# Softplus of the Mamba time step: one table function on ScalarE in place of |x|, max, exp, log and a sum

## The chip, the core and the metric

The kernel runs on one core of a Trainium2 chip. The metric is the time of one execution on the device in microseconds, the median of several runs. The engines are PE (TensorE, matrix multiplication), DVE (VectorE), ACT (ScalarE), POOL (GpSimd) and SP (SyncE, which here only issues DMAs).

## What is computed

Two layers on an input of 4 x 1024 tokens x 256 channels. Each layer adds the outputs of an attention-like part and a feed-forward part, both of the layer norm of its input. The part that the change touches is the selective state-space scan of the first layer:

```python
dt = jnp.einsum('bsh,rh->bsr', input, W_dt_in)
dt = jnp.einsum('bsr,hr->bsh', dt, W_dt_out) + b_dt_out
dt = jax.nn.softplus(dt)
A_disc = jnp.exp(A[None, None] * dt[..., None])
B_disc = dt[..., None] * B[:, :, None, :]
# scan over time: x = a_t * x + b_t * u_t ;  y = sum over 16 states of c_t * x, + D * u_t
```

Beside it stand a gated feed-forward part with ternary weights (256 to 1024 to 256), and in the second layer a linear attention and another gated feed-forward part (256 to 704 to 256).

## The kernel before, in words

Everything is channel-major: a tile has 128 channels on the partitions and 512 tokens in the free dimension. A batch of 1024 tokens has two halves (j = 0, 1), and the 256 channels are two chunks (c = 0, 1). The scan has 256 (channel, state) pairs of groups: a *unit* covers 32 channels x 4 states for 512 tokens, there are 32 units in a half, 64 in a batch (`UNITS`) and 256 in all.

A unit n takes these steps. ACT makes the decay exp(A dt) from the time step (`decay`, L618 to L635) into one of three PSUM banks (`RING`), two units ahead of the scan. POOL multiplies dt*u by B (`into_state`, L985) into one of four SBUF tiles, three units ahead. DVE runs the scan (L1187) and multiplies by C (L1201), and PE adds up the states (L1492). Decay and product read `dtb`, in which each of 32 channels is repeated on four partitions. SP fills it by DMA, once from `dt_sb` (the time step) and once from `dtu` (time step times input), L555 to L568; both copies count up the same semaphore, on which decay and product wait.

All else is woven between the units. The loop of each engine has 364 slots (`SLOTS`), and the lists at the head of the file (`A_...` for ACT, `G_...` for POOL, `V_...` for DVE, `P_...` for PE) give the slot in which each step of each batch is issued, relative to the batch's first unit. Negative numbers lie in the batch before. The order within an engine is fixed by them. Between engines only semaphores count.

The time step of one half is made so. PE projects to 64 + 32 rows (`low`) and then to 128 channels in the bank `pz` (`pre`, L1430), once for each chunk. ACT reads the bank twice (`softplus_parts`, L731: |x + b| into `dt_sb`, L739, and max(x + b, 0) into `dtu`, L740), at the slots `A_SP`. The second read frees the bank for PE (`pre_free`). At the slots `A_EXP` ACT makes exp(-|x|) for both chunks (L745), at `A_LN` log(1 + that) (L750). At the slots `G_STEP` POOL adds the two parts (L979, counting up `dt_sum`) and multiplies by the input (L982, `dt_done`), one chunk at each slot. SP waits for `dt_sum` to issue the copy from `dt_sb` and for `dt_done` to issue the one from `dtu`. Exp and tanh need one table of ACT and the logarithm needs another, so a table load stands before the first L750 of a half and before the next decay.

The first half of the first batch is made before the loop, out of the `xr` banks. ACT does |x|, exp and log (L845 to L847) between the sums of magnitudes of the ternary weights (L608, L614), and DVE does max(x + b, 0) (L1302) between quantising the first and the second weight matrix.

Of the kernel before, what the change touches and what calls it, by code (L numbers as in the profile page):

```python
# [59 lines left out]
def of(first, middle, last):  # L60

    return first, middle, middle, last
# [28 lines left out]
    (-17, -13, 17, 19))  # L91
A_EXP = of((-11, 16),
    (-12, 21),
    (-11, 21))
A_LN = of((-7, 24),
# [216 lines left out]
def two_layer_kernel(nc, x_tok, x_cm, small_in, w_up, w_gate, w_down, wq, wkv, bkv, wo, w1, w2, w3, out):  # L312
# [3 lines left out]
    with ExitStack() as ctx:  # L316
# [122 lines left out]
        pre_ps = sem("pre_ps"); pre_free = sem("pre_free")  # L439
        sp_abs = sem("sp_abs"); sp_exp = sem("sp_exp"); sp_parts = sem("sp_parts")  # L440
        dt_sum = sem("dt_sum"); dt_done = sem("dt_done")
# [157 lines left out]
        def _(act):  # L599
# [130 lines left out]

            def softplus_parts(b, j, c):  # L731
                k = 2 * j + c
                act.wait_ge(pre_ps, 4 * b + k + 1)
                if b or j:

                    for q in range(NQ):
                        slot, loaded = dtb_slot(b - (j == 0), 2 * (1 - j) + c, q)
                        act.wait_ge(dtb_in[slot], loaded)
                nc.scalar.activation(dt_sb[:, c, :], pz[:, :], ACT.Abs, bias=cols[:, 0, c:c + 1]).then_inc(sp_abs, 1)  # L739
                nc.scalar.activation(dtu[:, c, :], pz[:, :], ACT.Relu, bias=cols[:, 0, c:c + 1]).then_inc(pre_free, 1)  # L740

            def softplus_exp(b, j):
                for c in range(KC):
                    act.wait_ge(sp_abs, 4 * b + 2 * j + c + 1)
                    nc.scalar.activation(dt_sb[:, c, :], dt_sb[:, c, :], ACT.Exp, scale=-1.0).then_inc(sp_exp, 1)  # L745

            def softplus_ln(b, j):
                for c in range(KC):
                    act.wait_ge(sp_exp, 4 * b + 2 * j + c + 1)
                    nc.scalar.activation(dt_sb[:, c, :], dt_sb[:, c, :], ACT.Ln, bias=1.0).then_inc(sp_parts, 1)  # L750

# [91 lines left out]
            for c in range(KC):  # L843
                act.wait_ge(pre_ps, c + 1)
                nc.scalar.activation(dt_sb[:, c, :], xr[:, 1 + c, :], ACT.Abs, bias=cols[:, 0, c:c + 1]).then_inc(sp_abs, 1)  # L845
            softplus_exp(0, 0)
            softplus_ln(0, 0)  # L847
            magnitudes0(2, 0)
# [5 lines left out]
            act.wait_ge(setup_dve, 1)  # L854
            act.wait_ge(pre_free, 2)
            for n in range(LEAD):
                decay(n)
            seed_y(0, 0)
            for n in range(SLOTS):
# [44 lines left out]
                for p in range(4):  # L904
                    for b in due(n, A_SQUARE0, p):
                        squares0(b, p // 2, p % 2)
                    for b in due(n, A_NORM0, p):
                        normalise0(b, p // 2, p % 2)
                    for b in due(n, A_PARTS0, p):
                        parts0(b, p // 2, p % 2)  # L910
                    for b in due(n, A_SP, p):
                        softplus_parts(b, p // 2, p % 2)
                for j in range(NJ):
                    for b in due(n, A_LOW, j):
                        low(b, j)
                    for b in due(n, A_EXP, j):
                        softplus_exp(b, j)
                    for b in due(n, A_LN, j):
                        softplus_ln(b, j)


        @block.gpsimd
        def _(pool):
# [52 lines left out]
            def time_step(b, j, c):  # L976
                k = 2 * j + c
                pool.wait_ge(sp_parts, 4 * b + k + 1)
                nc.gpsimd.tensor_tensor(out=dt_sb[:, c, :], in0=dt_sb[:, c, :], in1=dtu[:, c, :], op=ALU.add)\  # L979
                    .then_inc(dt_sum, 1)  # L980
                pool.wait_ge(dt_sum, 4 * b + k + 1)
                nc.gpsimd.tensor_tensor(out=dtu[:, c, :], in0=dt_sb[:, c, :], in1=xs0[:, j, c, :], op=ALU.mult)\  # L982
                    .then_inc(dt_done, 1)
# [81 lines left out]
            low_part0(0, 0, 1)  # L1065
            pool.wait_ge(pre_free, 2)
            time_step(0, 0, 0)
# [38 lines left out]
        def _(dve):  # L1106
# [192 lines left out]
            quantise0(0)  # L1299
            for c in range(KC):  # L1300
                dve.wait_ge(sp_abs, c + 1)
                nc.vector.tensor_scalar(dtu[:, c, :], xr[:, 1 + c, :], cols[:, 0, c:c + 1], 0.0, ALU.add, ALU.max)\  # L1302
                    .then_inc(pre_free, 1)
            quantise0(1)
# [40 lines left out]
        def _(pe):  # L1345
# [23 lines left out]
            def z_free(name, b, n):  # L1369
                if Z_BEFORE[name, b, n] is not None:  # L1370
# [3 lines left out]
                    elif what == "low":  # L1374
                        pe.wait_ge(low_sb, 2 * m + k + 1)
                    elif what == "pre":
                        pe.wait_ge(pre_free, 4 * m + k + 1)
                    elif what == "down":
                        pe.wait_ge(x2_done, 4 * m + k + 1)
                    elif what == "dens":  # L1380
                        pe.wait_ge(den_read, 2 * m + k + 1)
                    elif k == 0:
                        pe.wait_ge(kv_kept, m + 1)
                    else:
                        pe.wait_ge(ksum_done, m + 1)
# [378 lines left out]
```

## Time and profile before

| | |
|---|---|
| median of 3 runs | 784.89 us |
| lowest, highest | 782.34, 785.0 us |
| the profiled execution | 783.38 us |
| its span, first to last instruction | 781.8 us |
| busy: PE, DVE, POOL, ACT | 679.9, 640.1, 586.5, 581.4 us |
| mean granted TensorE clock | 0.962 |

All views are of the profiled execution. Busy times are of the engine's own instructions; the granted clock is a share of full speed, where 1.0 is 2.4 GHz and 0.5 is 1.2 GHz. The chain that ended last is followed back from the last instruction, at each step to what released it. "issue" is time in which an engine waited for nothing that the profile shows.

### The profile page before, as it was taken

How to read it: one execution, taken by the hardware profiler on the slowest of the kernel's cores; microseconds unless marked ns; L12 is line 12 of the kernel's file. 1: busy time of each engine (PE TensorE's matmuls, PEld its weight loads, DVE VectorE, ACT ScalarE, POOL GpSimd, SP SyncE). 2: the span in 40 equal slices, each digit the busy share in tenths (PEclk: the TensorE clock that was granted, in tenths of full speed). 3: DMA queues.
4: the chain of work that ended last, by engine and by line, in shares of the span. 5: the costliest groups of instructions: out<-in, count | busy, mean ns of one | idle time of the engine just before them, and what ended most of it. 6: DMA issues, size and time to landing. Idle time of an engine off the chain costs nothing.

```text
span 781.8 us, 11044 instructions
## 1 busy us (share of the span) xinstructions
PE 679.9 (87%) x3066; PEld 296.4 (38%) x3066; DVE 640.1 (82%) x836; ACT 581.4 (74%) x1289; POOL 586.5 (75%) x539
## 2 busy tenths in 40 slices
PE   4437559688979899999989999999899999898998
PEld 2111113224424444435424454334335543353573
DVE  3999798999888988889989998889899999972131
ACT  4775676698999965788999875898999747665630
POOL 2577698999879895797979896888988985943231
PEclk9997568889999999999999999999999999999999
DMA  9742246144424250536342524335141615000001
GB/s 323 194 135 59 80 106 137 30 137 104 111 47 111 58 140 19 127 90 150 79 93 74 132 57 92 102 92 151 28 112 55 162 30 132 15 13 1 1 1 54
DMA packets 40770, 71.04 MB, mean 91 GB/s; under 512 B 3907, under 2 KB 10374, under 8 KB 40710
## 3 DMA queue, kind: packets, MB, share of 16 engines
q1 hardware_dynamic: 38406, 66.15, 33.9%
q10 hardware_dynamic: 2304, 4.20, 1.4%
q8 instruction: 25, 0.41, 0.2%
q14 instruction: 35, 0.29, 0.1%
HBM read 32.06 MB, written 4.72 MB: 47 GB/s over the span
## 4 chain that ended last, share of the span: by engine, by line
PE 48%; ACT 19%; issue 12%; DVE 10%; POOL 9%; DMA 1%; ACTq 0%; DVEq 0%; SPq 0%; POOLq 0%
PE pa L1410 13%; POOL b_ring L995 5%; DVE xr L1187 4%; PE y L1492 4%; PE pz L1511 3%; PE px L1624 3%; PE px L1547 3%; PE pz L1507 2%; PE px L1620 2%; PE px L1544 2%; PE pz L1565 2%; ACT junk L686 2%; ACT xr L634 2%; DVE prod L1201 2%; PE px L1597 1%
## 5 line engine op out<-in xcount | busy, mean ns | idle before, releaser
L995 POOL TENSOR_TENSOR b_ring<-dtb,bc 128x512 f32<-128x512 f32 x256 | 323.9, 1280 | 39.3 <-DVE xr L1187 28.5
L634 ACT ACTIVATE xr<-dtb,small 128x512 f32<-128x512 f32 x256 | 176.4, 691 | 38.7 <-DVE prod L1201 29.9
L1187 DVE TENSOR_TENSOR_SCAN xr<-xr,carry,b_ring 128x512 f32<-128x512 f32 x128 | 163.9, 1281 | 13.1 <-ACT xr L634 12.9
L1187 DVE TENSOR_TENSOR_SCAN xr<-xr,b_ring 128x512 f32<-128x512 f32 x128 | 156.6, 1224 | 20.9 <-ACT xr L634 14.6
L1201 DVE TENSOR_TENSOR prod<-xr,bc 128x512 f32<-128x512 f32 x256 | 172.5, 674 | 0.8 <-PE y L1492 0.7
L1410 PE MATMUL pa<-wide,q_w 128*128 128x512 f16 (+1 forms) x384 | 98.1, 388 | 9.4 <-ACT th L668 3.1
L1014 POOL TENSOR_TENSOR hid_raw<-th,hid_raw 128x512 f16<-128x512 f32 (+1 forms) x48 | 55.4, 1157 | 42.2 <-ACT hid_raw L672 42.1
L1492 PE MATMUL y<-prod,small 128*32 128x512 f32 x512 | 74.6, 657 | 6.1 <-DVE prod L1201 6.1
L1410 PE MATMUL pa<-xh,q_up 128*128 128x512 f16 x128 | 51.9, 405 | 25.9 <-DVE th L1207 23.3
L1008 POOL TENSOR_TENSOR hid<-th,hid 128x512 f16<-128x512 f32 x48 | 55.6, 1159 | 23.6 <-ACT hid L659 23.6
L1221 DVE SCALAR_TENSOR_TENSOR th<-th,pa 128x512 f32<-128x512 f32 (+1 forms) x48 | 32.6, 679 | 39.8 <-ACT th L668 20.3
L1410 PEld LDWEIGHTS pa<-wide,q_w 128*128 128x128 f16 (+1 forms) x384 | 35.4, 102 | 72.1 <-issue 35.7
L643 ACT ACTIVATE th<-pa,scale_sb 128x512 f32<-128x512 f32 x64 | 43.3, 676 | 22.8 <-PE pa L1410 22.8
L1410 PE MATMUL pa<-xh,q_gate 128*128 128x512 f16 x128 | 53.1, 415 | 7.5 <-ACT hid L654 4.7
L668 ACT ACTIVATE th<-pa 128x512 f32<-128x512 f32 (+1 forms) x48 | 28.2, 587 | 37.0 <-PE pa L1410 30.3
L1410 PE MATMUL pa<-xl,q_gate 128*128 128x512 f16 x128 | 52.6, 411 | 0.0
L1410 PE MATMUL pa<-xl,q_up 128*128 128x512 f16 x128 | 51.8, 405 | 0.0
L1207 DVE SCALAR_TENSOR_TENSOR th<-th,pa 128x512 f32<-128x512 f32 x64 | 43.2, 676 | 6.7 <-ACT th L643 6.5
L1511 PE MATMUL pz<-hid,q_down 128*128 128x512 f16 x192 | 44.1, 379 | 0.8 <-DVE xc L1236 0.7
L1214 DVE TENSOR_TENSOR th<-th,pa 128x512 f32<-128x512 f32 x48 | 32.6, 679 | 6.7 <-PE pa L1410 6.3
L1624 PE MATMUL px<-hid_raw,q_w 128*128 128x512 f16 x156 | 37.1, 379 | 0.0
L1565 PEld LDWEIGHTS pz<-vx,k_all 128*128 128x128 f32 x256 | 32.4, 191 | 10.3 <-issue 6.1
(199 smaller groups left out, 1254.2 us busy)
## 6 DMA issues: line engine op xcount, KB each, us to landing
bc<-bc_scratch SPq DMA_DIRECT2D x64, 256.0 KB, 3.1
dtb<-dt_sb SPq DMA_DIRECT2D x64, 256.0 KB, 4.3
dtb<-dtu SPq DMA_DIRECT2D x64, 256.0 KB, 4.8
xtok<-in_x_tok SPq DMA_DIRECT2D x8, 512.0 KB, 5.7
xc<-in_x_cm SPq DMA_DIRECT2D x8, 512.0 KB, 6.4
out_cm<-xc ACTq DMA_DIRECT2D x16, 256.0 KB, 2.1
wide<-in_w SPq DMA_DIRECT2D x2, 704.0 KB, 12.0
hid_raw<-in_w_up SPq DMA_DIRECT2D x1, 1024.0 KB, 7.8
```

What stands on the lines that cost most here:

```text
L634: nc.scalar.activation(xr[:, n % RING, :], dtb[:, 0, slot, :], ACT.Exp, scale=a_neg[:, k:k + 1]).then_inc(a_done, 1)
L643: nc.scalar.activation(th0[:, s % 2, :], pa[:, 0, :], ACT.Tanh, scale=scale_sb[:, 0, 0:1])\
L995: nc.gpsimd.tensor_tensor(out=b_ring[:, n % BRING, :], in0=dtb[:, 1, slot, :], in1=bc[:, 0, nb, :], op=ALU.mult).then_inc(b_done, 1)
L1008: nc.gpsimd.tensor_tensor(out=hid0[:, slot0(s), 1, :], in0=th0[:, s % 2, :], in1=hid0[:, slot0(s), 0, :], op=ALU.subtract).then_inc(lo0_do ...
L1014: nc.gpsimd.tensor_tensor(out=hid1[0:rows, s, 1, :], in0=th1[0:rows, s % 2, :], in1=hid1[0:rows, s, 0, :], op=ALU.subtract).then_inc(lo1_d ...
L1187: nc.vector.tensor_tensor_scan(out=bank, data0=bank, data1=b_ring[:, n % BRING, :], initial=carry[:, v:v + 1] if j else 0.0, op0=ALU.mult, ...
L1201: nc.vector.tensor_tensor(out=prod[:, n % PROD, :], in0=xr[:, n % RING, :], in1=bc[:, 1, nb, :], op=ALU.mult).then_inc(prod_done, 1)
L1410: last = mm(bank[0:rows, :], w[:, k, f * P:f * P + rows], part[k], start=(n == 0), stop=(n == 2 * KC - 1))
L1492: last = mm(y[q * CB:(q + 1) * CB, :], reduce_w, prod[:, (4 * g + q) % PROD, :], start=False, stop=(g % 4 == 3), tile_position=(0, q * CB))
L1511: last = mm(pz[:, :], q_down[:, i, cut], hid0[:, slot0(s), w, :], start=(i == 0 and w == 0), stop=False)
L1565: last = mm(kv_cols[c], k_all[:, term, t % 2, c * P:(c + 1) * P], vx[:, t % 2, c, :], start=False, stop=(t % (NT // 2) == NT // 2 - 1 and ...
L1624: last = mm(bank[:, :], q_w3[0:rows, f, c * P:(c + 1) * P], hid1[0:rows, j * FT1 + f, w, :], start=False, stop=(f == FT1 - 1 and w == 1))
```

## The change

ACT makes the time step from its biased input with the function Softplus. In the loop `step_inputs` adds the bias and frees the bank with one Identity pass at the slots `A_SP`, and `softplus` does the rest at `A_LN`, in place, and counts up `dt_sum`. `A_EXP` is gone, as are POOL's sum and its wait. Before the loop Softplus reads the bank itself, with the bias, and DVE's two passes are gone. The waits of PE for the bank follow: `pre_free` counts two fewer, since the first two passes no longer count it up.

```diff
-            def softplus_parts(b, j, c):
+            def step_inputs(b, j, c):
...
-                nc.scalar.activation(dt_sb[:, c, :], pz[:, :], ACT.Abs, bias=cols[:, 0, c:c + 1]).then_inc(sp_abs, 1)
-                nc.scalar.activation(dtu[:, c, :], pz[:, :], ACT.Relu, bias=cols[:, 0, c:c + 1]).then_inc(pre_free, 1)
-
-            def softplus_exp(b, j):
+                nc.scalar.activation(dt_sb[:, c, :], pz[:, :], ACT.Identity, bias=cols[:, 0, c:c + 1]).then_inc(pre_free, 1)
+
+            def softplus(b, j):
                 for c in range(KC):
-                    act.wait_ge(sp_abs, 4 * b + 2 * j + c + 1)
-                    nc.scalar.activation(dt_sb[:, c, :], dt_sb[:, c, :], ACT.Exp, scale=-1.0).then_inc(sp_exp, 1)
-
-            def softplus_ln(b, j):
-                for c in range(KC):
-                    act.wait_ge(sp_exp, 4 * b + 2 * j + c + 1)
-                    nc.scalar.activation(dt_sb[:, c, :], dt_sb[:, c, :], ACT.Ln, bias=1.0).then_inc(sp_parts, 1)
+                    act.wait_ge(pre_free, 4 * b + 2 * j + c - 1)
+                    nc.scalar.activation(dt_sb[:, c, :], dt_sb[:, c, :], ACT.Softplus).then_inc(dt_sum, 1)
...
                 act.wait_ge(pre_ps, c + 1)
-                nc.scalar.activation(dt_sb[:, c, :], xr[:, 1 + c, :], ACT.Abs, bias=cols[:, 0, c:c + 1]).then_inc(sp_abs, 1)
-            softplus_exp(0, 0)
-            softplus_ln(0, 0)
+                nc.scalar.activation(dt_sb[:, c, :], xr[:, 1 + c, :], ACT.Softplus, bias=cols[:, 0, c:c + 1]).then_inc(dt_sum, 1)
...
             def time_step(b, j, c):
                 k = 2 * j + c
-                pool.wait_ge(sp_parts, 4 * b + k + 1)
-                nc.gpsimd.tensor_tensor(out=dt_sb[:, c, :], in0=dt_sb[:, c, :], in1=dtu[:, c, :], op=ALU.add)\
-                    .then_inc(dt_sum, 1)
                 pool.wait_ge(dt_sum, 4 * b + k + 1)
...
             quantise0(0)
-            for c in range(KC):
-                dve.wait_ge(sp_abs, c + 1)
-                nc.vector.tensor_scalar(dtu[:, c, :], xr[:, 1 + c, :], cols[:, 0, c:c + 1], 0.0, ALU.add, ALU.max)\
-                    .then_inc(pre_free, 1)
             quantise0(1)
...
                     elif what == "pre":
-                        pe.wait_ge(pre_free, 4 * m + k + 1)
+                        if m or k >= 2:
+                            pe.wait_ge(pre_free, 4 * m + k - 1)
+                        else:
+                            pe.wait_ge(dt_sum, k + 1)
```

## Rows read from the trace of the kernel before

**Rows 1.** The page, part 1: busy time, share of the span, instructions.
```profile
PE 679.9 (87%) x3066; PEld 296.4 (38%) x3066; DVE 640.1 (82%) x836; ACT 581.4 (74%) x1289; POOL 586.5 (75%) x539
```
**Rows 2.** The page, part 4: the chain that ended last, by engine.
```profile
PE 48%; ACT 19%; issue 12%; DVE 10%; POOL 9%; DMA 1%; ACTq 0%; DVEq 0%; SPq 0%; POOLq 0%
```
**Rows 3.** Windows: length, busy time (instructions) by engine, granted clock, DMA.
```profile
36.40:128.00 91.60, 53.20 (x165) 14.43 (x166) 81.61 (x98) 61.06 (x142) 69.91 (x60) 0.78 0.43 108
128.00:217.00 89.00, 75.59 (x343) 29.75 (x342) 82.90 (x101) 72.49 (x159) 82.91 (x82) 0.94 0.38 93
...
305.00:393.00 88.00, 85.24 (x402) 37.70 (x396) 78.95 (x97) 73.64 (x168) 75.38 (x69) 1.00 0.41 100
...
569.00:657.00 88.00, 86.49 (x433) 40.76 (x431) 82.74 (x113) 66.16 (x140) 72.92 (x61) 1.00 0.42 100
```
**Rows 4.** Groups of ACT: line, operation, tiles, count, busy us, mean ns, idle before.
```profile
L750 ACT ACT_TABLE_LOAD x8 | 10.3, 1283 | 0.1
L634 ACT ACT_TABLE_LOAD x8 | 10.3, 1283 | 0.9 <-DMA dtb<-dtu 0.8
...
L740 ACT ACTIVATE dtu<-pz,small 128x512 f32<-128x512 f32 x14 | 9.6, 683 | 0.0
...
L739 ACT ACTIVATE dt_sb<-pz,small 128x512 f32<-128x512 f32 x14 | 9.5, 677 | 2.4 <-PE pz L1433 2.2
...
L750 ACT ACTIVATE dt_sb<-dt_sb 128x512 f32<-128x512 f32 x16 | 9.2, 621 | 0.1
L745 ACT ACTIVATE dt_sb<-dt_sb 128x512 f32<-128x512 f32 x16 | 9.1, 621 | 0.0
```
**Rows 5.** Groups of POOL, the sum of the two parts; columns as above.
```profile
L979 POOL TENSOR_TENSOR dt_sb<-dt_sb,dtu 128x512 f32<-128x512 f32 x16 | 21.1, 1316 | 20.2 <-ACT dt_sb L750 20.2
```
**Rows 6.** Timeline before the loop: start us, duration us, instruction, [idle before].
```profile
19.30 0.69 ACT L845 ACTIVATE dt_sb<-xr,small 128x512 f32<-128x512 f32 x1
...
20.81 1.01 PE L1633 MATMUL y<-mag,otok 128*128 128x1 f32 x4
...
21.32 1.41 DVE L1302 TENSOR_SCALAR dtu<-xr,small 128x512 f32<-128x512 f32 x2
...
23.08 1.29 DVE L1136 TENSOR_SCALAR k_all<-hid_raw,scale_sb 128x2048 f16<-128x2048 f32 x1
...
26.77 2.13 POOL L982 TENSOR_TENSOR dtu<-dt_sb,xs 128x512 f32<-128x512 f32 x1
...
28.50 0.16 DVE L1126 TENSOR_SCALAR scale_sb<-y 128x1 f32<-128x1 f32 x1 [0.72 <-PE y L1633]
...
28.94 2.28 DVE L1136 TENSOR_SCALAR k_all<-hid_raw,scale_sb 128x2048 f16<-128x2048 f32 x1
```
**Rows 7.** Pieces of the chain from the first scan on: start us, us, what.
```profile
36.40 1.23 DVE xr L1187
...
82.37 0.59 ACT dtu L740
...
91.25 1.14 ACT dt_sb L745 x2
...
106.02 1.14 ACT L750
...
257.83 0.62 ACT dt_sb L745
...
332.99 0.48 ACT dtu L740
...
426.52 1.04 ACT dt_sb L745 x2
```
**Rows 8.** Timeline of DVE: the scans behind two of these pieces and a block.
```profile
93.20 1.23 DVE L1187 TENSOR_TENSOR_SCAN xr<-xr,b_ring 128x512 f32<-128x512 f32 x1 [2.36 <-ACT xr L634]
...
110.56 1.23 DVE L1187 TENSOR_TENSOR_SCAN xr<-xr,b_ring 128x512 f32<-128x512 f32 x1 [1.13 <-ACT xr L634]
...
428.38 1.23 DVE L1187 TENSOR_TENSOR_SCAN xr<-xr,b_ring 128x512 f32<-128x512 f32 x1 [0.87 <-ACT xr L634]
```

More of the change, by code:

```diff
@@ L91 @@
     (-17, -13, 17, 19))
-A_EXP = of((-11, 16),
-    (-12, 21),
-    (-11, 21))
 A_LN = of((-7, 24),
@@ L439, in two_layer_kernel @@
         pre_ps = sem("pre_ps"); pre_free = sem("pre_free")
-        sp_abs = sem("sp_abs"); sp_exp = sem("sp_exp"); sp_parts = sem("sp_parts")
         dt_sum = sem("dt_sum"); dt_done = sem("dt_done")
@@ L854, in _ @@
             act.wait_ge(setup_dve, 1)
-            act.wait_ge(pre_free, 2)
             for n in range(LEAD):
@@ L911, in _ @@
                     for b in due(n, A_SP, p):
-                        softplus_parts(b, p // 2, p % 2)
+                        step_inputs(b, p // 2, p % 2)
                 for j in range(NJ):
@@ L915, in _ @@
                         low(b, j)
-                    for b in due(n, A_EXP, j):
-                        softplus_exp(b, j)
                     for b in due(n, A_LN, j):
-                        softplus_ln(b, j)
+                        softplus(b, j)
         @block.gpsimd
@@ L1065, in _ @@
             low_part0(0, 0, 1)
-            pool.wait_ge(pre_free, 2)
             time_step(0, 0, 0)
```

## The prediction, made before the change was run

> **What bounds the kernel now.** I read five views in this order: the page's busy times, the chain by engine, the windows, the groups of ACT's instructions, and the chain piece by piece around each time step.
>
> The page [rows 1] shows no engine near its full span: PE 680 us of 781.8, DVE 640, POOL 587, ACT 581. The chain that ended last [rows 2] is 48% PE, 19% ACT, 10% DVE and 9% POOL, so a microsecond taken from ACT is not a microsecond of the span. ACT is busy for 74% of the span and 19% is on the chain: about a quarter of what it does decides anything.
>
> The windows [rows 3] say where. From 36 to 128 us DVE is busy for 81.61 of 91.60 us and ACT for 61.06. TensorE's granted clock averages 0.78 there, between its levels of 2.4 and 1.2 GHz. From 128 to 217 us DVE and POOL are both at 93%. From 305 to 393 us PE is busy for 85.24 of 88.00, and from 569 to 657 us for 86.49 of 88.00. Whatever ACT gives back there, PE leaves 2.8 and 1.5 us to be gained. The early stretches are where a saving can pass.
>
> **What the change removes.** The time step is made eight times (four batches, two halves). In seven of them ACT now issues two Abs, two Relu, two Exp, a table load and two Ln, and the next decay has to load its own table back [rows 4]. Afterwards it issues two Identity in place of Abs, a load, two Softplus in place of Ln, and the load back. A half loses two Relu and two Exp: 2 x 683 + 2 x 621 ns = 2.6 us, over seven halves 18.3 us. The first half loses two Exp and two Ln of 621 ns and gives its Abs passes of 0.69 us [rows 6] to Softplus: 2.5 us. ACT should fall by 20.7 us, to about 560.7.
>
> POOL loses 16 sums of 1316 ns [rows 5], 21.1 us, to about 565.4. DVE loses the two passes at the start that took 1.41 us together [rows 6]. No DMA and no PE work is added or removed.
>
> Softplus itself is in no row. Its nearest rows are Ln and Exp over the same tile at 621 ns each, and Abs and Relu with a bias at 677 and 683 [rows 4]. I take 0.62 us, or 0.69 with the bias, since four functions over this tile differ by no more than the bias does. The bounds are a pass of this length with no table load at all, and two loads with two passes. Both are rivals below.
>
> **What waits move.** SP issues the copies of the time step to the decay's tile once the time step is made. This signal now comes from ACT's Softplus and not POOL's sum, so about 1.3 us sooner. For the second 128 channels it comes a long way ahead, but the copy of the product still waits for POOL, and each decay waits for both copies. SP's order is the same and nothing is queued behind a new wait: I cost it at zero. The cover is that second copy. Without it a decay could start 1.3 us sooner, but DVE rather than the copies holds the ring. The PSUM bank of the time step comes free after one ACT pass in place of two, about 0.6 us sooner. PE uses this once: its second projection waited behind the Relu at 82.37 us [rows 7]. POOL stood 20.2 us waiting for the Ln [rows 5]. The loop's waits stay, since Softplus comes at the Ln's place. What shrinks is the work behind them, by one sum in each pair.
>
> **The sum, by what stands on the chain.**
>
> At the start, the chain runs through ACT's magnitude passes and PE's small sum to DVE's thresholds at 28.50, for which DVE had waited 0.72 us. ACT's passes come 3.0 us sooner: four passes go, 2.5 us, and the load moves to 19.30, into the wait for the second projection. PE's sum then releases DVE near 25.5. DVE is late next. PE had the sum for the second matrix at 21.8, but DVE read it behind its two passes, at 22.7 [rows 6]. It can start 0.8 us sooner, be free at 27.0 in place of 27.8, and so begin the third matrix 1.5 us sooner. Against it, POOL's products now move from 26.8 into DVE's passes at 23. The same pass over 2048 columns took 1.29 us there and 2.28 at 28.94, while POOL worked [rows 6]. One such slowdown is 0.99. The later passes may be freed of theirs, or not, so I take half of one: 1.5 - 0.5 = **1.0 us**, bounds -0.5 (two slowdowns) and 1.5. The first scan stood at 36.40 [rows 7].
>
> At the first half-step of the loop, Relu (0.59) and the two Exp (1.14) stand on the chain at 82.37 and 91.25 [rows 7]. The scan behind them had waited 2.36 us for ACT [rows 8], so both fit in: **1.7 us**.
>
> At 257.83, one Exp, 0.62 on the chain: **0.6 us**. The other one stands there partly as issue time and I leave it out.
>
> At 426.52, two Exp, 1.04 on the chain, but the scan behind had waited only 0.87 [rows 8], and DVE and PE had no gap before it. **0.9 us**. The Relus of this half also stand on the chain, yet DVE worked without a pause beside them: nothing.
>
> At 332.99, a Relu of 0.48, and one like it 168 us later. Both lead into PE's fullest stretches: nothing, at most 1.0.
>
> POOL: none of the removed sums is a piece of the chain. POOL's 9% of the chain against its 75% busy would make 21.1 us worth 2.5 at most. The stretch where it is 93% busy holds two sums, so I take half of one: **0.6 us**.
>
> The block of load, two Ln and load stays as long as it was. It stands on the chain at 106.02 and at two more halves.
>
> Sum: 1.0 + 1.7 + 0.6 + 0.9 + 0.6 = 4.8 us. The profiled execution took 783.38 us and would take 778.6. The median of the three runs is 784.89, 1.5 above, which gives **780.1 us**, 0.6% faster. A measurement of this kernel can tell about 0.5% (3.9 us) from no change, so the forecast stands close to that line.
>
> **The rivals.**
>
> *The gain stays in the gaps.* Two or three engines are nearly full at once. Where a Relu or Exp leaves the chain, DVE or PE may be a few tenths behind it. For it: PE's 97 and 98% [rows 3] and DVE without a pause at 412 to 427 us. Against: the 2.36 us wait at 93.20. Only the start remains, then, and perhaps the first term: 1 to 2 us, 783.4.
>
> *Softplus lies in the table of Exp and tanh.* Then the change also removes all 16 loads of 1283 ns [rows 4], which it does not say. On the chain these stand six times in three halves (1.14 and 0.93 at 106 us, 1.28 and 1.28, 1.28 and 0.36), 6.3 us: 780.1 - 6.3 = 773.8. For it: nothing here shows which functions lie together, except that Abs and Relu need no load beside Exp, and Ln does. Against: Ln, the nearest in kind, lies apart.
>
> *Slower: Softplus is not one pass.* If it takes two tables and two passes, each half pays 1.28 + 2 x 0.62 = 2.52 us more. The place is the block between two decays. Behind it the scan had waited for ACT in five of the seven halves (1.13 us at 110.56, the least 0.40), so the ring is already empty there and the extra passes through: 5 x 2.52 = 12.6. The time would be 784.89 - 4.8 + 12.6 = 792.7. It turns the sign from 4.8 / 5 = 0.96 us more in a half, a Softplus pass of 1.10 us. Against it: the Ln of this kernel is 16 passes and 8 loads [rows 4]: one pass to a tile, one load to a pair of tiles.
>
> The Trainium skill (ScalarE: Activation LUTs, "Same chain, other wiring") says that a multipass function is two table sets and two full ACTIVATEs over one output, and names Ln. By that rule, were Softplus made so, the time would be this rival's. The Ln rows do not show it.
>
> **The numbers.** Forecast 0.50, its own spread 776 to 782.5. Gaps 0.25. One table 0.10. Two passes 0.07. 0.08 is left for an order that falls otherwise, either way, such as a stretch more or less at TensorE's lower level. The range is 773 to 786: it takes in the forecast, the gaps and the one table, and leaves out two passes and most of the rest, some 0.15. Faster by over 0.5% (under 781.0): three quarters of the forecast, the one table and a little of the rest, 0.53. Slower by over 0.5% (above 788.8): two passes and part of the rest, 0.10. Within: 0.37.
>
> **What would show it.** Right: Softplus passes near 0.62 us (0.69 at the start), 17 table loads in all as before, ACT near 561 and POOL near 565 us busy, the first scan near 35.5 in place of 36.40, and the wait of 2.36 before the scan at about 93 us shrunk below 1. Wrong: loads gone (one table), Softplus above 1.1 us or more than one load each (two passes), PE's windows from 305 us on just as long and DVE's waits for ACT no less (gaps), or a mean granted clock well off 0.96.

## The result and the profile after

Five executions of each kernel gave a median of 777.24 us for the changed one (775.64 to 779.94) and 784.48 us for the one before: a ratio of 0.992, 95% interval 0.990 to 0.994. That is 7.2 us faster, where 4.8 were forecast. The same file, run again beside later experiments, gave 774.41 us and a ratio of 0.988 (0.986 to 0.991). Two measurements of one program thus lie 3 us apart, and this is the grain of what follows. Two executions of the experiments, 844.32 us (e5, the profiled one) and 969.93 us (e6), were in a slower state at a mean granted clock of 0.82 and 0.68; the ratios leave them out, and of e5 no profile is used.

The page of the changed kernel, busy times and the chain by engine [rows 1, 2]:

```profile
PE 676.4 (87%) x3066; PEld 297.5 (38%) x3066; DVE 637.5 (82%) x834; ACT 566.0 (73%) x1257; POOL 565.8 (73%) x523
...
PE 46%; ACT 17%; issue 13%; POOL 10%; DVE 9%; DMA 2%; SPq 1%; DVEq 0%; ACTq 0%; POOLq 0%
```

POOL is where the forecast had it (565.4). ACT fell by 15.4 us, not 20.7. The groups of ACT [rows 4] show that nothing is missing:

```profile
L735 ACT ACTIVATE dt_sb<-pz,small 128x512 f32<-128x512 f32 x14 | 9.5, 679 | 2.4 <-PE pz L1413 2.2
L740 ACT ACT_TABLE_LOAD x7 | 9.0, 1283 | 0.1
L630 ACT ACT_TABLE_LOAD x7 | 9.0, 1283 | 0.1
...
L740 ACT ACTIVATE dt_sb<-dt_sb 128x512 f32<-128x512 f32 x14 | 8.0, 621 | 0.1
...
L597 ACT ACT_TABLE_LOAD x1 | 1.3, 1283 | 0.7 <-PEq L1737 0.7
...
L835 ACT ACT_TABLE_LOAD x1 | 1.3, 1283 | 0.0
...
L604 ACT ACT_TABLE_LOAD x1 | 1.3, 1283 | 0.0
...
L835 ACT ACTIVATE dt_sb<-xr,small 128x512 f32<-128x512 f32 x2 | 1.3, 684 | 0.0
```

A Softplus pass takes 621 ns, like Ln, and there are 17 loads, as before. The passes of the step took 38.8 us in the groups before (two Abs of 0.69 with them) and take 18.8 now. The busy time fell by less because passes that follow one another overlap by some 0.1 us: two Exp of 0.62 covered 1.14 us together [rows 7]. A sum of durations is not what an engine gets back: its overlaps with the neighbours go too.

The timeline before the loop, answering to [rows 6]:

```profile
19.11 1.28 ACT L835 ACT_TABLE_LOAD   x1
...
20.41 1.27 ACT L835 ACTIVATE dt_sb<-xr,small 128x512 f32<-128x512 f32 x2
...
21.17 3.48 POOL L964 TENSOR_TENSOR dtu<-dt_sb,xs 128x512 f32<-128x512 f32 x2 [5.93 <-ACT dt_sb L835]
...
21.69 1.28 ACT L604 ACT_TABLE_LOAD   x1
...
22.20 1.32 DVE L1117 TENSOR_SCALAR k_all<-hid_raw,scale_sb 128x2048 f16<-128x2048 f32 x1
...
23.43 2.30 DVE L1120 TENSOR_SCALAR th<-hid_raw,scale_sb 128x2048 f16<-128x2048 f32 x1
...
27.47 1.29 DVE L1117 TENSOR_SCALAR k_all<-hid_raw,scale_sb 128x2048 f16<-128x2048 f32 x1
...
28.67 1.28 DVE L1120 TENSOR_SCALAR th<-hid_raw,scale_sb 128x2048 f16<-128x2048 f32 x1
...
29.48 1.59 POOL L977 TENSOR_TENSOR b_ring<-dtb,bc 128x512 f32<-128x512 f32 x1 [4.83 <-DMA dtb<-dtu]
...
32.91 1.23 DVE L1168 TENSOR_TENSOR_SCAN xr<-xr,b_ring 128x512 f32<-128x512 f32 x1
```

The first scan stands at 32.91 in place of 36.40: 3.5 us, about half of the gain, before the loop begins. DVE's first pass over the third matrix takes 1.29 us at 27.47, where it had taken 2.28 beside POOL at 28.94. POOL is now done with its products at 24.7 and waits 4.83 us for the first copy, just while DVE quantises.

The scan that had waited 2.36 us for ACT [rows 8] and its three forerunners, from DVE's timeline, without any wait now:

```profile
79.13 1.22 DVE L1168 TENSOR_TENSOR_SCAN xr<-xr,b_ring 128x512 f32<-128x512 f32 x1
...
82.64 1.23 DVE L1168 TENSOR_TENSOR_SCAN xr<-xr,b_ring 128x512 f32<-128x512 f32 x1
...
84.37 1.22 DVE L1168 TENSOR_TENSOR_SCAN xr<-xr,b_ring 128x512 f32<-128x512 f32 x1
...
86.08 1.22 DVE L1168 TENSOR_TENSOR_SCAN xr<-xr,b_ring 128x512 f32<-128x512 f32 x1
```

How the rest adds up is best read from when each scan starts. For one profiled execution each, the start of the scan of a unit, less that of the kernel before (us):

```
unit  before  after  again  e1     e2     e4     e6     e7     e8     e10    e11    e12
   0   36.40   -3.5   -3.3   -3.4    0.6   -3.4   -3.4   -3.2   -3.4   -3.4   -3.7   -3.0
  16   83.01   -3.9   -6.0   -3.7   -2.7   -2.7   -2.2   -2.7   -3.9   -2.9   -3.2   -2.3
  24  103.00   -6.8   -8.6   -3.9   -5.3   -5.2   -4.3   -5.2   -6.8   -5.6   -6.1   -3.9
  48  161.58   -7.0   -8.9   -4.1   -5.6   -7.0   -4.6   -5.2   -4.3   -4.8   -5.7   -5.1
  56  178.00   -4.6   -6.5   -4.0   -5.6   -6.3   -2.2   -2.4   -4.4   -2.4   -5.1   -2.6
  80  239.11   -4.3   -6.3   -4.1   -5.6   -6.6   -2.2   -2.4   -0.4   -1.3   -2.5   -2.4
  88  259.25   -3.0   -5.0   -4.0   -5.8   -4.9   -0.9   -0.9   -0.6   -1.5   -2.5    1.2
  96  280.14   -3.7   -5.6   -4.0   -6.5   -5.7   -1.6   -1.5    2.4   -1.1   -2.0    0.4
 112  328.27   -3.6   -5.5   -4.3   -6.7   -5.9   -1.8   -1.8    2.1   -1.3   -2.2    0.2
 120  348.21   -4.2   -6.0   -4.3   -7.3   -6.5   -1.8   -2.3    1.6   -1.8   -2.7    0.8
 144  410.19   -4.2   -6.0   -4.3   -7.3   -6.5   -1.8   -2.3    3.5   -1.2    1.6    0.0
 152  428.38   -5.2   -7.0   -4.3   -8.3   -7.5   -2.7   -3.3    2.5   -2.2    0.6    1.6
 160  450.19   -5.8   -7.6   -4.3   -8.9   -4.7   -2.0   -3.9    4.7   -1.5    7.2    9.5
 176  496.50   -6.2   -7.9   -4.3   -9.3   -4.7   -2.0   -4.3    4.7   -1.5    7.2    9.5
 184  516.20   -6.7   -8.5   -4.3   -9.8   -5.3   -2.0   -4.9    4.1   -2.1    6.6   10.5
 216  596.29   -7.2   -8.9   -4.3  -10.9   -6.3   -3.1   -5.9    6.1   -2.5   10.5   10.9
 224  617.43   -6.1   -7.9   -4.3   -9.8   -4.3   -2.0   -4.9    9.6   -0.4   18.4   19.4
 255  700.79   -6.1   -7.8   -4.2   -9.8   -4.3   -2.0   -4.9    9.6   -0.4   18.5   19.4
```

In the column "after", by differences taken before rounding, the loop gains 2.9 us between units 16 and 24, 0.6 from 88 to 96, 0.6 from 112 to 120, 1.6 from 144 to 160 and 0.6 from 176 to 184. It loses 2.4 from 48 to 56, 1.3 from 80 to 88 and 1.0 from 216 to 224. The timeline of PE and the windows of the changed kernel show what PE did at the first loss:

```profile
161.20 2.08 PE L1524 MATMUL px<-wkv_sb,wide 128*128 128x512 f32 x2
...
167.21 1.02 PE L1524 MATMUL px<-wkv_sb,wide 128*128 128x512 f32 x2
```

```profile
140.00:160.00 20.00, 13.70 (x53) 5.39 (x50) 16.82 (x21) 16.62 (x39) 19.65 (x21) 0.76 0.55 135
160.00:180.00 20.00, 20.00 (x80) 7.32 (x78) 18.22 (x22) 14.73 (x27) 16.62 (x15) 0.88 0.22 58
```

One pair of products takes 2.08 us and the next of its kind 1.02: PE was at its lower level (1.2 GHz) for a part of 160 to 180 us, while it was busy without a pause. The kernel before did that work, 7 us later, at a granted clock of 1.00. In the clock record of the changed kernel this stretch at the lower level lasts from 154.7 to 165.0 us. In before, e1, e2 and e8 the corresponding one ends within 1 us of the scan of unit 48, and none of them loses anything up to unit 56. In the changed kernel, its repetition, e3, e6, e7 and e10 it reaches 10 us or more past that scan, and all of these lose 2.4 us or more. e4, in which it ends 6 us past, loses 0.7. (In e12 it ends 5 us past and 2.5 are lost; why is not shown.)

The second loss is at 241 us. DVE waits there for PE, which had been at the lower level from 229.8 to 233.2 us and had worked without a pause since. The row of the changed kernel, and that of the kernel before:

```profile
243.36 0.69 DVE L1202 SCALAR_TENSOR_TENSOR th<-th,pa 128x512 f32<-128x512 f32 x1 [1.97 <-PE pa L1390]
```

```profile
246.30 0.69 DVE L1221 SCALAR_TENSOR_TENSOR th<-th,pa 128x512 f32<-128x512 f32 x1 [0.74 <-PE pa L1410]
```

Before, e1 and e2 have no stretch at the lower level between 165 and 430 us, and lose nothing here. A third stretch, 560.9 to 564.3 us, costs 0.7 at unit 206.

The clock also gives something. The kernel before was at the lower level from 438.6 to 442.1 us, the changed one was not. The same eight products, before and after:

```profile
438.00 2.97 PE L1410 MATMUL pa<-wide,q_w 128*128 128x512 f16 x8
```

```profile
433.51 1.89 PE L1390 MATMUL pa<-wide,q_w 128*128 128x512 f16 x8
```

From the scan of unit 157 to that of 159 the kernel before takes 6.8 us, and so do e1 (6.8), e4 (6.5) and e6 (6.6), which have that stretch too. The changed kernel, its repetition, e2, e3 and e7 have none there and take 5.2. So 1.3 of the 1.6 us from 144 to 160 are the clock's: e4, without the Relus and the Exp but with that stretch, lacks them.

The loss of 1.0 at the end undoes a gain: at unit 216 a wait of the scan of 1.08 us is gone, and two units later a wait for ACT has grown from 0.23 to 1.27. The changed kernel makes the gain, and in its profiled execution PE's clock takes some 3 us of it back on balance (2.4, 1.3 and 0.7 less 1.3). The second profiled execution loses the same amounts in the same three places. Why the lower level falls where it does stays open.

### The profile page after: what moved, and what is told of

It reads as the page before. It is cut to its first block, busy times and chain, and to the rows that moved or that the text cites. A ratio compares the mean times of both kernels' runs of the same rounds, so it can differ in the third digit from the quotient of the medians.

```text
span 775.4 us, 10992 instructions
## 1 busy us (share of the span) xinstructions
PE 676.4 (87%) x3066; PEld 297.5 (38%) x3066; DVE 637.5 (82%) x834; ACT 566.0 (73%) x1257; POOL 565.8 (73%) x523
## 4 chain that ended last, share of the span: by engine, by line
PE 46%; ACT 17%; issue 13%; POOL 10%; DVE 9%; DMA 2%; SPq 1%; DVEq 0%; ACTq 0%; POOLq 0%
PE pa L1390 12%; DVE xr L1168 5%; POOL b_ring L977 4%; PE y L1472 3%; PE px L1604 3%; PE pz L1491 3%; PE px L1527 3%; ACT junk L682 2%; PE px L1524 2%; PE px L1600 2%; PE pz L1487 2%; ACT xr L630 2%; DVE prod L1182 2%; PE pz L1545 2%; PE pz L1566 2%
## 5 line engine op out<-in xcount | busy, mean ns | idle before, releaser
L1168 DVE TENSOR_TENSOR_SCAN xr<-xr,carry,b_ring 128x512 f32<-128x512 f32 x128 | 163.9, 1281 | 12.2 <-ACT xr L630 10.2
L1390 PE MATMUL pa<-wide,q_w 128*128 128x512 f16 (+1 forms) x384 | 96.1, 382 | 9.4 <-ACT th L664 3.1
```

The source lines that it names most:

```text
L1168: nc.vector.tensor_tensor_scan(out=bank, data0=bank, data1=b_ring[:, n % BRING, :], initial=carry[:, v:v + 1] if j else 0.0, op0=ALU.mult, ...
L1390: last = mm(bank[0:rows, :], w[:, k, f * P:f * P + rows], part[k], start=(n == 0), stop=(n == 2 * KC - 1))
```

## The experiments

Each was run beside the kernel before on the same chip: e1 to e4 on one, e5 to e8 on a second and e9 to e12 on a third. So the ratios compare better than the medians. Medians, ratios and 95% intervals:

| | median us | ratio to before | interval |
|---|---|---|---|
| changed kernel | 777.24 | 0.992 | 0.990 to 0.994 |
| changed kernel, again (e9) | 774.41 | 0.988 | 0.986 to 0.991 |
| e1 start only | 780.02 | 0.996 | 0.994 to 0.998 |
| e2 loop only | 778.00 | 0.993 | 0.990 to 0.995 |
| e3 POOL busy at the start | 779.24 | 0.994 | 0.991 to 0.997 |
| e4 Exp table, no loads | 779.11 | 0.993 | 0.991 to 0.996 |
| e5 Exp put back | 777.74 | 0.994 | 0.992 to 0.997 |
| e6 Relu put back | 780.00 | 0.994 | 0.991 to 0.996 |
| e7 POOL's sum put back | 776.09 | 0.992 | 0.989 to 0.994 |
| e8 two passes, one load more | 795.22 | 1.016 | 1.014 to 1.019 |
| e10 two passes more | 781.46 | 0.997 | 0.995 to 0.999 |
| e11 Softplus two slots earlier | 801.51 | 1.023 | 1.020 to 1.025 |
| e12 Softplus from the bank | 796.31 | 1.016 | 1.013 to 1.018 |

**e1, the start alone, and e2, the loop alone.** e1 is the kernel before with Softplus ahead of the loop, without DVE's two passes and POOL's first two sums. e2 is the reverse.

```diff
 e1, against the kernel before
-                nc.scalar.activation(dt_sb[:, c, :], xr[:, 1 + c, :], ACT.Abs, bias=cols[:, 0, c:c + 1]).then_inc(sp_abs, 1)
-            softplus_exp(0, 0)
-            softplus_ln(0, 0)
+                nc.scalar.activation(dt_sb[:, c, :], xr[:, 1 + c, :], ACT.Softplus, bias=cols[:, 0, c:c + 1]).then_inc(dt_sum, 1)
...
+                if b or j:
...
 e2, against the changed kernel
-                nc.scalar.activation(dt_sb[:, c, :], xr[:, 1 + c, :], ACT.Softplus, bias=cols[:, 0, c:c + 1]).then_inc(dt_sum, 1)
+                nc.scalar.activation(dt_sb[:, c, :], xr[:, 1 + c, :], ACT.Abs, bias=cols[:, 0, c:c + 1]).then_inc(sp_abs, 1)
...
```

> Only the part before the loop is changed, the loop is that of the kernel before. The theory that half of the gain is made before the first scan: the first scan stands near 32.9 us as in the changed kernel (36.40 before), and the time is 3 to 3.5 us below before, near 781. The rival, that DVE or PE takes the start's gain back in the first half: under 1.5 us below before. The forecast had put this part at 1.0 us.

> Only the loop is changed, the start is that of the kernel before. If the parts add up, it is the other half: first scan at 36.4, time about 3.5 to 4 us below before (781). If the loop's share depends on the start (the stretches at TensorE's lower level fall elsewhere), it is anything between 0 and 6 us below. The wait of 2.36 us before the 20th scan should be gone in either case.

e1 is 0.996, 3.2 us, and its column holds -3.4 to -4.3 from the first unit to the last: what the start gives is kept. e2 is 0.993, 5.9 us, more than the 3.5 to 4 expected, and its wait of 2.36 us is gone. Its profiled execution gains 10.4 us from the first unit to the last with nothing lost at units 48 to 56 and 80 to 88, but that execution was the fastest of twelve (773.78 to 782.55 us). The parts sum to 9 us and together give 6.3 in the first measurement and 9.3 in the second. They add up within what two measurements of one program differ by.

**e3, POOL kept busy at the start.** Three products on POOL, into tiles that nothing has used yet, in the time in which it waits for the first copy. Not shown here: DVE waits for them at the loop's fifth slot, behind the first scan.

```diff
             time_step(0, 0, 1)
+            for n in range(3):
+                nc.gpsimd.tensor_tensor(out=prod[:, 3 + n, :], in0=xs0[:, 0, 0, :], in1=xs0[:, 0, 1, :], op=ALU.mult)\
+                    .then_inc(busy, 1)
```

> The changed kernel with three more products on POOL before the loop, in the 4.8 us in which it waited for the first copy; their result is not used. If DVE's passes over the third weight matrix are fast there because POOL stands still, they go back from 1.29 and 1.28 us towards 2.28 and 2.22, and the first scan comes 1.5 to 2.5 us later (34.5 to 35.5) though POOL had the time to spare. If the gain of the start is only ACT's and DVE's removed passes, those DVE passes stay at 1.29 and the first scan stays near 32.9, or moves by what POOL is late.

Its timeline, DVE and POOL:

```profile
24.23 6.67 POOL L1052 TENSOR_TENSOR prod<-xs 128x512 f32<-128x512 f32 x3
...
28.04 1.73 DVE L1121 TENSOR_SCALAR k_all<-hid_raw,scale_sb 128x2048 f16<-128x2048 f32 x1
...
29.70 2.28 DVE L1124 TENSOR_SCALAR th<-hid_raw,scale_sb 128x2048 f16<-128x2048 f32 x1
...
30.86 3.91 POOL L978 TENSOR_TENSOR b_ring<-dtb,bc 128x512 f32<-128x512 f32 x2
...
33.58 2.01 DVE L1127 TENSOR_TENSOR q_down<-th,k_all 128x1536 f16<-128x1536 f16 x1
...
37.09 1.23 DVE L1172 TENSOR_TENSOR_SCAN xr<-xr,b_ring 128x512 f32<-128x512 f32 x1
```

DVE's passes are back at up to 2.28 us, POOL's three products take 2.2 us each in place of 1.3, and the first scan comes at 37.09, 4.2 us after that of the changed kernel. POOL's first real product is only 1.4 us late. The difference is DVE, slowed while POOL works. The median rose by 2.0 us against the changed kernel's first measurement and by 4.8 against its second; the two can't tell whether the whole 4.2 came through.

The Trainium skill (SBUF — State Buffer, "Who interferes with whom") says that VectorE, in a perf mode that uses two ports, contends with GpSimd for the pair of ports that they share, and that whichever of the two issues first holds the pair for the whole instruction. The rows agree that the two slow each other, 1.29 us with POOL at rest and up to 2.28 beside it; which of them held the ports they do not show.

**e4, no table load.** Exp in the place of Softplus, so the time step is exp(x): this leaves out the softplus and keeps the pass.

```diff
-                    nc.scalar.activation(dt_sb[:, c, :], dt_sb[:, c, :], ACT.Softplus).then_inc(dt_sum, 1)
+                    nc.scalar.activation(dt_sb[:, c, :], dt_sb[:, c, :], ACT.Exp).then_inc(dt_sum, 1)
```

> The changed kernel with Exp in the place of Softplus, so that the time step is exp(x) and not its softplus, and every table load after the first goes. It measures what the loads are worth, the rival of the one table. By the chain before, which had them six times in three halves, 6.3 us below the changed kernel (771). If the passes behind are held by DVE and PE instead, 1 to 3 us below (775). A pass of Exp is as long as one of Softplus, 0.62 us, so that only the loads differ: ACT's busy time falls by 16 x 1.28 = 20.5 us.

Its busy times from the page; the wait of DVE for ACT (us in all, count, longest); and one row of DVE's timeline, at the key-value matrices of the third batch. Then the scan behind the loop's first block, in the changed kernel and in e4:

```profile
PE 678.3 (87%) x3066; PEld 297.1 (38%) x3066; DVE 638.8 (82%) x834; ACT 545.7 (70%) x1241; POOL 564.9 (73%) x523
```

```profile
DVE xr L1168 <- ACT xr L630: 22.6, 26, 3.1
```

```profile
598.48 1.62 DVE L1233 SCALAR_TENSOR_TENSOR kvx<-v_bias_sb,ksum,kvx 128x128 f32<-128x128 f32 x2
```

```profile
103.79 1.23 DVE L1168 TENSOR_TENSOR_SCAN xr<-xr,b_ring 128x512 f32<-128x512 f32 x1 [1.13 <-ACT xr L630]
```

```profile
104.14 1.22 DVE L1168 TENSOR_TENSOR_SCAN xr<-xr,b_ring 128x512 f32<-128x512 f32 x1
```

ACT's busy time is 20.3 us below that of the changed kernel, and the time is not: 779.11 against 777.24 and 774.41. The 6.3 us that the forecast had read from the chain for this rival do not show in the total. In places they do: the waits of 1.13 and 0.54 us behind the loop's first two blocks are gone, and between units 24 and 48 the column e4 gains 1.8 us where that of the changed kernel gains 0.2. Behind two later blocks 0.6 us are gained in the same way and returned within the half. In all, DVE waits as long for ACT as with the loads, 22.6 us against 22.5.

What takes the gain back is mostly one place. In two batches the pair of small DVE operations at L1233 takes 2.68 and 1.62 us in place of 0.61. In the changed kernel POOL stands still at those points, waiting 1.83 and 3.08 us for Softplus; here Exp is done earlier and POOL works, and DVE is slowed as at the start. Between units 144 and 224 the column e4 loses 2.2 us where that of the changed kernel gains 1.9. Of these 4.1 us the two pairs make 3.1, and the rest is less than the 1.3 that PE's stretch at the lower level cost above (here 433.7 to 437.1 us).

**e5, e6 and e7: each removed part put back**, with a result that is overwritten.

```diff
 e5, at the old slots of the exponential
+                    nc.scalar.activation(dtu[:, c, :], dt_sb[:, c, :], ACT.Exp)
 e6, second read of the bank
-                nc.scalar.activation(dt_sb[:, c, :], pz[:, :], ACT.Identity, bias=cols[:, 0, c:c + 1]).then_inc(pre_free, 1)
+                nc.scalar.activation(dt_sb[:, c, :], pz[:, :], ACT.Identity, bias=cols[:, 0, c:c + 1])
+                nc.scalar.activation(dtu[:, c, :], pz[:, :], ACT.Relu, bias=cols[:, 0, c:c + 1]).then_inc(pre_free, 1)
 e7, in time_step, in the loop
+                    nc.gpsimd.tensor_tensor(out=dtu[:, c, :], in0=dt_sb[:, c, :], in1=xs0[:, j, c, :], op=ALU.add)\
+                        .then_inc(extra, 1)
```

> The changed kernel with the two Exp of each half put back on ACT at their old slots, their result overwritten by POOL's product; 14 passes, 8.7 us of ACT. By the forecast's sum they are 1.1 + 0.6 + 0.9 = 2.7 us of the gain: time 2 to 3 us above the changed kernel, and in the profile the unit times lose 1.1 us between units 16 and 24, 0.6 between 80 and 96 and 0.9 between 144 and 160. If TensorE's clock decides more than that, the executions spread by as much as that sum and the medians are within 1 us.

> The changed kernel with the second read of the bank (Relu) put back, which also frees the bank one pass later; 14 passes, 9.6 us of ACT. The forecast gave these 0.6 us at the first half-step and nothing later: 0.5 to 1 us above the changed kernel. If the Relus that stood on the chain at 333, 413, 417 and 501 us count as well, 2.5 us.

> The changed kernel with an addition of the same size put back on POOL ahead of each product in the loop, its result overwritten; 14 passes, 17.9 us of POOL. The signal for the copies of the time step stays ACT's. The forecast gave the sums 0.6 us, at most 2.5. Expected: within 1 us of the changed kernel. If POOL is the bound from 128 to 217 us, the unit times lose 1.3 to 2.6 us between units 32 and 72.

The times of all three lie within 3 us of the changed kernel's first measurement and can't be told from it. Against its second, e5 and e6 are 3 and 6 us slower, so the times leave open what the Exp and the Relus are worth. Since e5 has no profile of use, the Exp's share rests on the columns alone: the 0.6 from 88 to 96 stands in e6, with the Relus back, and in e7, with the sums back, so it is the Exp's.

e6's column says more of the Relus. With them back, the 0.6 us from unit 112 to 120, the 0.6 from 176 to 184 and another 0.4 from 160 to 176 are gone (all 0.0), and the gain from 16 to 24 is 2.1 and not 2.9. So the Relus at 333 and 501 us were worth what they stood for on the chain, and the forecast had put them at nothing. e7 keeps all of these (0.6, 0.6, 0.4, 2.5): 14 sums on POOL, 17.9 us of it, are worth nothing that can be seen.

**e8 and e10: the block made longer.** e8 puts two Ln passes ahead of the Softplus pair, which brings a load of their own table; e10 puts two Softplus passes there, without a load.

```diff
                     act.wait_ge(pre_free, 4 * b + 2 * j + c - 1)
+                    nc.scalar.activation(dtu[:, c, :], dt_sb[:, c, :], ACT.Ln, scale=0.0, bias=1.0)
+                for c in range(KC):
                     nc.scalar.activation(dt_sb[:, c, :], dt_sb[:, c, :], ACT.Softplus).then_inc(dt_sum, 1)
```

> The changed kernel with two Ln passes ahead of the two Softplus of each half in the loop, their result overwritten, so that the block between two decays holds two more passes (1.24 us) and, if Ln and Softplus lie in different tables, one more load (1.28 us). It prices the rival of two tables and two passes. By the forecast each half passes it on in five of seven: 5 x 2.52 = 12.6 us above the changed kernel (790). Since taking the loads out gave nothing, the theory now is that the stretches are held by PE and DVE with some slack for ACT: then 2 to 6 us, and most of it in the halves in which a scan already waited for ACT behind the block.

> The changed kernel with two more Softplus passes in each block of the loop, their result overwritten: 14 passes of 0.62 us, 8.7 us of ACT, without another load. Two Ln passes and a load (17.7 us) had cost 18. If the block passes every microsecond on, 8.7 us above the changed kernel (786). If there is slack for one part of it and only the load used it up, 3 to 5 us (781).

DVE's waits for ACT in e8 and its scan behind the block of the third half, which in the changed kernel had waited 0.54 us:

```profile
DVE xr L1170 <- ACT xr L630: 42.0, 32, 3.6
```

```profile
183.18 1.29 DVE L1170 TENSOR_TENSOR_SCAN xr<-xr,carry,b_ring 128x512 f32<-128x512 f32 x1 [2.98 <-ACT xr L630]
```

e8 adds 17.7 us to the loop's blocks and takes 18 us more than the changed kernel (21 more than its second measurement). The wait of 0.54 became 2.98, the added 2.52 almost whole. e10 adds 8.7 us of durations, of which 7.4 are busy time of ACT (573.4 us against 566.0), as passes overlap; it takes 4.2 us more than the first measurement and 7.1 more than the second, which ran beside it. So the block passes on nearly all that is added to it. It gives back much less when 2.56 us are taken out of it (e4): a scan that had waited 1.13 or 0.54 us for it can gain no more than that, and where POOL comes sooner with it, it meets DVE.

**e11, Softplus two slots earlier**, and **e12, the second chunk straight from the bank**, the two tries at a faster version.

```diff
 e11
-A_LN = of((-7, 24),
-    (-8, 25),
-    (-8, 25))
+A_LN = of((-9, 22),
+    (-10, 23),
+    (-10, 23))
 e12, in step_inputs; A_LN is not used
+                nc.scalar.activation(dt_sb[:, 0, :], dt_sb[:, 0, :], ACT.Softplus).then_inc(dt_sum, 1)
+                nc.scalar.activation(dt_sb[:, c, :], pz[:, :], ACT.Softplus, bias=cols[:, 0, c:c + 1])\
+                    .then_inc(dt_sum, 1)
```

> The changed kernel once more, unchanged, on one chip with the three below. It shows how far executions of one program lie apart: 777 us in the median, a spread of some 4 us that goes with where TensorE's lower level falls.

> The changed kernel with the Softplus of each half two slots earlier on ACT. POOL's wait of 11.5 us for it should go to under 3. If that wait is worth something, 1 to 3 us below the changed kernel. If it is idle time off the path, as the sums on POOL were, nothing, and the block only falls on other neighbours: within 2 us either way.

> The changed kernel with the Softplus of the second chunk read from the bank with its bias, and that of the first just ahead of it, at the second chunk's slot: seven Identity passes less (4.7 us of ACT), the block of load, two Softplus and load four to nine slots sooner. The bank is held 2 us longer. If ACT's passes outside the block are worth a third of their length, as Exp and Relu were, 1.5 us below the changed kernel. If the longer hold of the bank or the new neighbours of the block decide, 0 to 5 us above.

Both were far outside what was expected. POOL's wait for Softplus in the loop is gone in e11, and it is 24 us slower than the changed kernel's first measurement. Rows of its timelines of ACT and DVE, and the scan of the same unit in the changed kernel:

```profile
610.74 1.28 ACT L740 ACT_TABLE_LOAD   x1
612.03 1.15 ACT L740 ACTIVATE dt_sb<-dt_sb 128x512 f32<-128x512 f32 x2
```

```profile
615.28 1.23 DVE L1168 TENSOR_TENSOR_SCAN xr<-xr,b_ring 128x512 f32<-128x512 f32 x1 [5.00 <-ACT xr L630]
```

```profile
593.92 1.23 DVE L1168 TENSOR_TENSOR_SCAN xr<-xr,b_ring 128x512 f32<-128x512 f32 x1 [1.27 <-ACT xr L630]
```

This scan already waited 1.27 us for its decay. With the block put ahead of that decay, it waits 5.00. The profile of the changed kernel shows the place as a bad one beforehand: its scan had nothing to spare for a block of 3.7 us. In all, DVE's waits for ACT in its scans are 36.6 us, 14 more than in the changed kernel. PE was at the lower level from 438.7 to 449.0 us and from 619.6 to 626.5, where the changed kernel has no such stretch; how much of the other 10 us that explains is not shown.

Of the 26 us that e12's profiled span is longer (801.1 against 775.4), 9 are at one line of DVE, in two batches. The first of the two, in POOL's timeline and in DVE's:

```profile
437.32 1.26 POOL L964 TENSOR_TENSOR dtu<-dt_sb,xs 128x512 f32<-128x512 f32 x1
438.56 1.25 POOL L977 TENSOR_TENSOR b_ring<-dtb,bc 128x512 f32<-128x512 f32 x1
439.78 1.14 POOL L996 TENSOR_TENSOR hid_raw<-th,hid_raw 128x512 f16<-128x512 f32 x1
440.88 1.25 POOL L1003 TENSOR_TENSOR wide<-wide,q_min 128x512 f32<-128x512 f32 x1
442.10 1.14 POOL L953 TENSOR_TENSOR xl<-xs,xh 128x512 f16<-128x512 f32 x1
```

```profile
437.77 5.89 DVE L1233 SCALAR_TENSOR_TENSOR kvx<-v_bias_sb,ksum,kvx 128x128 f32<-128x128 f32 x2
```

Two DVE operations over 128 columns, 0.61 us together in all batches of the changed kernel, last from 437.77 to 443.66 (the first takes 5.63 us, the second 0.34). That is as long as POOL goes from one instruction to the next without a gap, and they end 0.4 us after POOL's last. In the third batch the pair takes another 4.5 us. In the changed kernel POOL waits for Softplus at both places. That POOL is the cause is read from this coincidence, here and in e4, four times in all; no run varied it alone. The other 17 us are not accounted for in full: PE was at the lower level for 10.2 us at each of the two places, and the profiled execution was the slowest of seven (795.55 to 802.75). No version was found that beats the changed kernel.

## Why the prediction was right, and where its terms were off

The direction held and the time lies in the range, but the sum's terms for the start, the first half-step, the Exp pair and POOL were mis-sized, the Relus and the clock were missing from it, and the prices of two rivals were off. That the total came near is in part luck: the terms that were too small by 5 us (2.5, 1.2 and 1.5) stand against two that were too large by 1.3 and a clock that took 3 back.

*The start, 1.0 us with bounds -0.5 and 1.5.* It gave 3.5 (in e1, which has only this, the median fell by 3.2). The step that failed is "the later passes may be freed of theirs, or not, so I take half of one". DVE began the third matrix at 27.03, 1.5 us sooner, as forecast; the other 2.0 lie behind that. The later passes were freed of nearly all: POOL's two sums were gone and its next work waited for a copy, so that DVE's passes over the third matrix ran almost alone: DVE's work on it took 5.5 us (27.0 to 32.5) in place of 7.5. The bound should have included all of them: that POOL's products slow DVE's passes stood in the rows, and e3 shows that POOL's rest sets the length of these passes.

*The first half-step, 1.7 us.* It gave 2.9 (2.5 to 2.9 in the other runs with one pass), against 2.1 in e6, so that 0.4 to 0.8 hangs on the Relu (one execution each); the forecast had 0.6 for it. The wait of 2.36 us went whole, as its row said it could.

*The Exp at 257, 0.6 us,* gave 0.6.

*The Exp pair at 426, 0.9 us.* The wait of 0.87 us before the scan of unit 152 went, and the scan came 1.0 sooner. But it was no lasting gain. Two units later the scan waits 0.63 us for ACT and another two later 0.31, where it had not waited before, and by unit 157 nothing is left:

```profile
427.32 1.23 DVE L1168 TENSOR_TENSOR_SCAN xr<-xr,b_ring 128x512 f32<-128x512 f32 x1 [0.63 <-ACT xr L630]
```

What comes then, 1.6 us at unit 159, is the clock's but for 0.3. The forecast's cap was the wait of one scan; it did not ask whether the scans behind it would wait instead.

*The Relus at 333 and 501, nothing.* 0.6 each, by e6, and 0.4 more between units 160 and 176. PE's windows of 97 and 98% do not say that no piece ahead of them counts: they stood on the chain, and the chain was right.

*POOL, 0.6 us.* Nothing, by e7. A share of the chain that belongs to other instructions of the engine is no argument for these.

*Not in the sum.* PE's clock took some 3 us on balance in the profiled execution (mean granted clock 0.949, before 0.962). It was named only as an order that falls otherwise.

*The rivals.* "The gain stays in the gaps" did not happen. Softplus does not lie in the table of Exp: the loads are 17, as before. That rival was priced at 6.3 us; e4, which leaves the loads out, gains some 2 us up to unit 60 by it and nothing that can be seen in the total. Only the loads' own span on the chain was counted, and not what is late behind it. Softplus is one pass, as forecast. Two passes were priced at 12.6 us and cost 18 or more: nearly the whole added length (17.7 us over seven halves, by e8) comes through, not that of five halves.

## What to carry to other kernels

A piece of the chain is worth its length only if what stands behind it had waited, and only if the scans behind that do not wait in its place: the wait of 2.36 us foretold a lasting gain, while the one of 0.87 came back two and four scans later. An addition passes on nearly whole where the engine has no slack; a shortening is capped by the wait behind it. So price lengthening and shortening apart, each by an experiment. And before taking work from one of two engines that slow each other, ask what the other does in the time that comes free: at the start of this kernel POOL's rest was worth more than the removed instructions, and elsewhere, as far as the coincidences in e4 and e12 show it, POOL's idle wait keeps a pair of small DVE operations at 0.6 us.

## What the runs showed of the hardware

- DVE was held up beside POOL by far more than its own length: two operations of 0.61 us together took 5.89 beside five POOL instructions in a row (e12), 4.5, 2.68 and 1.62 in three more cases.
- The same DVE pass over 2048 columns takes 1.29 us alone and 2.28 beside POOL; POOL's product of 1.27 us takes 2.2 beside it.
- The executions of one program spread over 4 to 9 us (775.64 to 779.94; 773.78 to 782.55 in e2). Where PE's clock is at the lower level differs between executions in the first 60 us (35.3 to 55.7 us in one of the changed kernel, 19.7 to 53.8 in the other), and from 130 us on the stretches of the two agree within 2 us.
- In the changed kernel's profiled execution, stretches of 3.4 us at the lower level, with PE busy almost throughout, cost 0.7 and 1.3 us.
- Softplus, Ln and Exp over 512 columns all take 0.62 us, and a load between two tables 1.283 us in every one of the runs.
